# The product dt*x of a selective scan: its x operand copied by ScalarE into an idle PSUM bank

### What does this kernel compute?

```
x = x + conv_block(group_norm(x))       # layer 0, with the scan below
t = t + spectral_mix(layer_norm(t))     # layer 1
t = t + quantized_mlp(layer_norm(t))

# inside layer 0: 16 images, L = 4096, 192 channels, 16 states
xm = silu(conv1d(xm) + bias)
dt = softplus(dt_r @ dt_w + dt_b);  A = -exp(A_log)
for each position l:
    h = exp(dt_l * A) * h + (dt_l * x_l) * B_l
    y_l = sum over the 16 states of h * C_l
y = (y + xm * D) * silu(z)
```

### What was edited?

For each tile, ScalarE copies x from `xs` in SBUF to a bank of `ps_y` that holds no running sum at that time, and VectorE's product reads it there; `dt` is still read in SBUF. ScalarE has three more instructions in a run, at steps 16, 22 and 1, each behind a wait. TensorE waits for the product before it starts the next sums in that bank.

```diff
--- before.py
+++ after.py
@@ -289,6 +289,7 @@
         AX = Steps(sem("act_conv"), "xa0 xa1 xa2")
         DV = Steps(sem("dve_pre"), "keep m")
         DX = Steps(sem("dve_dtx"), "x0 x1 x2")
+        XC = Steps(sem("act_xc"), "xc0 xc1 xc2")
         PO = Steps(sem("pool_pre"), "e0 e1 l0 d0 e2 l1 d1 l2 d2")
         PEQ = Steps(sem("pe_post"), "mo0 mo1 mo2 op0 op1")
         DVQ = Steps(sem("dve_post"), "yg0 yg1 yg2")
@@ -480,6 +481,12 @@
                             if quad == 0:
 
                                 wait(pe, y_out, rr * 3 + (tile - 1))
+                                if tile == 0:
+
+                                    wait_step(pe, DX, r, "x2")
+                                if tile == 2 and pre:
+
+                                    wait_step(pe, DX, i1, "x0")
                                 if tile == 1 and post:
 
                                     wait_step(pe, ACQ, q, "ot1")
@@ -600,6 +607,10 @@
                                                    scale=a_neg[:, 2 * sv + j:2 * sv + j + 1])
                     ins.then_inc(da_ready, 1)
 
+                def copy_x(pv, tile, bank):
+
+                    nc.scalar.activation(ps_y[:, bank, :], xs[:, pv, tile, :], ACT.Copy).then_inc(XC.sem, 1)
+
                 def silu(out, in_, bias=0.0):
                     return nc.scalar.activation(out, in_, ACT.Silu, bias=bias)
 
@@ -619,6 +630,10 @@
                                 keep_states(s - 3, par)
                             elif not (isinstance(r, int) and r == 0):
                                 keep_states(UN + s - 3, 1 - par)
+                        if S and s == 1:
+
+                            wait_step(act, DX, r, "x1")
+                            copy_x(par, 2, par)
                         if pre:
                             if s == 0:
                                 wait_step(act, PC, i1, "cv2")
@@ -626,6 +641,15 @@
                                 wait_step(act, PE, i1 - 1, "z2")
                                 silu(xa[:, 1, :], bank_a).then_inc(AX.sem, 1)
                                 silu(xa[:, 2, :], bank_b).then_inc(AX.sem, 1)
+                            if s == 16:
+
+                                wait_step(act, AC, i1, "gs2")
+                                copy_x(nx, 0, par)
+                            if s == 22:
+                                if S:
+
+                                    act.wait_ge(y_out, r * 3 + 2)
+                                copy_x(nx, 1, nx)
                             if s in (1, 2):
                                 if s == 1:
                                     wait_step(act, DV, i1, "keep")
@@ -774,11 +798,12 @@
                                 wait_step(dve, AC, i1, "ex")
                                 nc.vector.tensor_scalar(xh[:, :, 0:TC], ab[:, :, :], 1.0, 1.0, ALU.add, ALU.subtract)\
                                   .then_inc(DV.sem, 1)
-                        for tile, at, mine, i, pv in ((0, 17, pre, i1, nx), (1, 22, pre, i1, nx), (2, 1, S, r, par)):
+                        for tile, at, mine, i, bank in ((0, 17, pre, i1, par), (1, 22, pre, i1, nx), (2, 1, S, r, par)):
                             if s == at and mine:
                                 wait_step(dve, PO, i, f"d{tile}")
+                                wait_step(dve, XC, i, f"xc{tile}")
                                 wait(dve, dx_stored[tile], i * 16)
-                                nc.vector.tensor_tensor(dtx[:, tile, :], dt_[:, tile, :], xs[:, pv, tile, :],
+                                nc.vector.tensor_tensor(dtx[:, tile, :], dt_[:, tile, :], ps_y[:, bank, :],
                                                         ALU.mult).then_inc(DX.sem, 1)
 
                 coef_v = coef[:, :, :, :, :, :].rearrange("c g (t k) b p j -> c (g t) k (b p j)", k=2)
```

### What did one profiled run look like?

How to read it: one execution, slowest core, us unless ns; L and a number is a source line. 1 busy time by engine, 2 the same in 40 slices (tenths; PEclk the granted TensorE clock), 3 DMA queues, 4 the chain that set the end, 5 groups by cost and what they waited for, 6 DMA issues and landing times. The chain is left out here.

```text
span 8879.2 us, 121717 instructions
## 1 busy us (share of the span) xinstructions
PE 8102.7 (91%) x30116; PEld 2862.8 (32%) x30116; DVE 7607.8 (86%) x9313; ACT 5648.0 (64%) x9816; POOL 6438.9 (73%) x3744
## 2 busy tenths in 40 slices
PE   2999999999999999999999999999869989978888
PEld 1222222222222222222222222222225445544444
DVE  4899999999999999999999999999957667768778
ACT  1667666666676667666766766676646645546666
POOL 0888888888888888888898888888955433323333
PEclk9999999999999999999999999999879999989999
DMA  6777777777777777777777777777758765465543
GB/s 147 195 193 201 195 195 196 194 201 195 195 199 201 193 193 201 198 195 189 206 205 202 200 203 197 196 201 195 201 130 197 177 184 149 142 145 116 130 110 93
DMA packets 869440, 1609.56 MB, mean 181 GB/s; under 512 B 81857, under 2 KB 247617, under 8 KB 858370
## 3 DMA queue, kind: packets, MB, share of 16 engines
q1 hardware_dynamic: 862594, 1530.05, 68.2%
q10 hardware_dynamic: 4608, 50.33, 1.4%
q0 software_dynamic: 1792, 25.17, 0.7%
HBM read 1345.18 MB, written 260.05 MB: 181 GB/s over the span
## 5 line engine op out<-in xcount | busy, mean ns | idle before, releaser
L791 POOL TENSOR_TENSOR p<-h,c_t 128x1024 f32<-128x1024 f32 x1536 | 3625.7, 2363 | 617.6 <-DVE h L755 616.1
L755 DVE TENSOR_TENSOR_SCAN h<-da,hst,ps_x 128x512 f32<-128x512 f32 x2304 | 2812.3, 1262 | 0.0
L747 DVE TENSOR_TENSOR ps_x<-ps_x,b_t 128x512 f32<-128x512 f32 x2304 | 1483.0, 689 | 419.2 <-PE ps_x L414 418.9
L414 PE MATMUL ps_pp<-xin,taps 96*128 96x512 f32 (+1 forms) x4608 | 1693.3, 606 | 28.3 <-ACT xin L704 28.3
L599 ACT ACTIVATE da<-dtb,a_neg 128x512 f32<-128x512 f32 x2304 | 1526.2, 711 | 111.2 <-DVE h L755 75.4
L414 PE MATMUL ps_x<-dtx,xsel 32*128 32x512 f32 x4608 | 1352.4, 665 | 203.3 <-DVE h L755 203.3
L791 POOL TENSOR_TENSOR dxb<-dxb,b_t 128x512 f32<-128x512 f32 x768 | 1035.0, 1348 | 138.0 <-DMA dxb<-dx_rows 137.6
L755 DVE TENSOR_TENSOR_SCAN h<-ps_x,hst,dxb 128x512 f32<-128x512 f32 x768 | 938.2, 1262 | 50.7 <-ACT ps_x L599 47.3
L599 ACT ACTIVATE ps_x<-dtb,a_neg 128x512 f32<-128x512 f32 x768 | 498.1, 683 | 725.4 <-DVE h L755 725.4
L414 PEld LDWEIGHTS ps_pp<-xin,taps 96*128 96x128 f32 (+1 forms) x4608 | 564.2, 162 | 1124.7 <-issue 1050.7
L414 PE MATMUL ps_pp<-xa,wm 128*128 128x512 f32 (+3 forms) x2048 | 774.8, 703 | 113.3 <-ACT dt L675 60.2
(11 more groups left out here) (158 smaller groups left out, 12136.4 us busy)
## 6 DMA issues: line engine op xcount, KB each, us to landing
dtb<-dt_rows SPq DMA_DIRECT2D x3072, 256.0 KB, 5.1
dxb<-dx_rows SPq DMA_DIRECT2D x768, 256.0 KB, 4.6
dt_rows<-dt SPq DMA_DIRECT2D x192, 256.0 KB, 3.3
dx_rows<-dtx SPq DMA_DIRECT2D x192, 256.0 KB, 5.1
b_xt<-in_x SPq DMA_DIRECT2D x32, 1536.0 KB, 13.0
b_dl<-delta_chunks SPq DMA_DIRECT2D x32, 1536.0 KB, 17.8
spectrum<-b_fa SPq DMA_DIRECT2D x128, 384.0 KB, 6.1
b_at<-spectrum SPq DMA_DIRECT2D x64, 768.0 KB, 8.8
```

What stands on the lines that cost most here:

```text
L414: return nc.tensor.matmul(out, lhsT, rhs, start=start, stop=stop)
L747: nc.vector.tensor_tensor(bu[:, j, :], bu[:, j, :], b_t[:, par, b, :], ALU.mult)\
L755: ins = nc.vector.tensor_tensor_scan(h[:, s % NH, j, :], decay[:, j, :], bu[:, j, :], hst[:, 2 * s + j:2 * s + j + 1], ALU.mult, ALU.add)
L791: return nc.gpsimd.tensor_tensor(out, a, b, op)
```

### What were the times without the change?

| | |
|---|---|
| time, median of 3 runs | 8941.25 us (8912.76 to 8976.92) |
| profiled execution, its own time | 8881.18 us, span 8879.2 us |
| TensorE matmul busy | 8102.7 us, 91% |
| VectorE busy | 7607.8 us, 86% |
| GpSimd busy | 6438.9 us, 73% |
| ScalarE busy | 5648.0 us, 64% |
| all products dt*x | 379.8 us in 192 instructions |

### What happened to the run time?

Change in run time: -0.39%.

| | before | after |
|---|---|---|
| median, 13 runs each | 8949.1 us (8912.76 to 8995.55) | 8928.32 us (8915.49 to 8938.3) |
| ratio, 95% interval | | 0.9961 (0.9946 to 0.9976) |
| profiled execution, its own time | 8881.18 us | 8927.69 us |
| VectorE busy, profiled execution | 7607.8 us | 7684.1 us |
| ScalarE busy | 5648.0 us | 5757.0 us |

By the ratio the changed kernel is 0.4% faster; 2.3% was forecast.

The account below looks back on a forecast made before the run. VectorE was taken to set the scan stage's pace; tile 1's 2.8 us, a little of the other tiles and TensorE's speed made 3.2 us per run, 205 us over 64 runs: 8736 us, between 8650 and 8850.

Parts of the forecast that it names:

- What bounds the stage: Scan stage: VectorE is the engine the others mostly wait for; where TensorE is ahead of it, it waits little.
- What the product costs: VectorE's `dt*x`, 192 calls: mean 1978 ns falls to 0.69 us with one operand in PSUM, removing 247 us of VectorE's time.
- What the saving is worth: Tile 1's product: nearly all of 4.58 us on the path, averaging 2.8 us; 3.2 us per run in all, 205 us.
- small additions: A little of the other tiles' savings and of TensorE's speed, taking tile 1's 2.8 us to 3.2 us per run.
- TensorE's speed: Behind TensorE's idle time at tile 1, four matmuls took 2.08 us instead of 1.13; some of this comes back.
- What is added: ScalarE: 192 copies of 0.68 us, 131 us, issued several steps ahead; neither they nor TensorE's new waits on the path.
- The way to the other side: TensorE, 91% busy, absorbs the saving and each copy delays a decay by 0.68 us: 9072 us; slower by over 1%: 0.03.

### Why was the prediction wrong?

**What bounds the stage: right.** The forecast took VectorE as the engine that the others wait for at the run's border (a run is a chunk of 512 positions, 64 in all). With the product's operand in PSUM and two small copies moved from VectorE to ScalarE the stall there was gone: TensorE's waits for scans fell from 231.9 to 0.9 us in 5000 and the kernel took 8594.63 us, against 8909.24 for the kernel before on that chip (ratio 0.9635, 0.9590 to 0.9679).

**What the product costs: right.** It was read that about 1.3 us of a call of `dt*x` is, on average, waiting for GpSimd inside the instruction, since a product of the same size with an operand in PSUM takes 689 ns. With x in PSUM all 192 took 648 to 689 ns, instead of up to 5277.

**What the saving is worth: here it failed.** The step was that nearly all of the 4.58 us that a 5.27 us product of tile 1 would save, as nothing but the next scan follows it, is on the path and so comes off the time; averaged over the runs and with small additions that made 3.2 us a run, 205 us in all. That the long product was on the path holds: in the kernel before, the 36 runs with it took 100.4 us and the others 95.4. But the wait was treated as a cost of that instruction. GpSimd has a row of products ready at that moment, and once the product `dt*x` no longer waits, the next instruction of VectorE that can be kept out is the copy of 96x12 numbers at the start of the next run. It took 5755 ns instead of 513, and in 61 runs it ended only with the last product of the row. It stops the scans, TensorE and GpSimd in the same way (4.82 us of idle time on TensorE, 4.04 before). **This is the main cause of the measured outcome: the wait was not removed but moved to the next copy.** With that copy and a smaller one moved to ScalarE the kernel went to 8594.63 us; with a copy of 128x12 numbers that has no purpose put in their place, it was back at 8913.9 us. Moving the two copies alone, without the product's operand in PSUM, gave 8910.72 us beside 8909.24 for the kernel before: then the product waits.

The stall even came more often after the change, in 61 runs instead of 36, and TensorE's waits for scans rose from 139.6 to 231.9 us in 5000. Up to the last product `dt*x` the profiled executions took 6427 us before and 6515 after, while the medians fell by 21 us. What decides in the kernel before whether a run stalls is open, and how often it stalled in the timed executions is not on record. The size was off too: with the stall really gone the kernel gained 314 us (8909.24 to 8594.63), not 205, and fell below the forecast range of 8650 to 8850.

The copy could be seen before. It took 513 ns on average for 12 numbers where the copy of one number beside it took 140. In the 36 stalled runs GpSimd had run dry when it began, and it took about 0.14 us; but in 24 others it took 0.80 to 1.23 us, so it was being kept waiting there already.

**TensorE's speed: the mechanism was right.** Some gain was added because four matmuls behind TensorE's idle time took 2.08 us instead of 1.13. In the changed kernel the granted clock was 1.00 from 3011 to 3024 us and 0.55 from 3033.4 to 3039, behind the idle stretch; 0.55 is about the lower of the two levels, 1.2 of 2.4 GHz. As the idle stretch stayed, so did this. Without the stall (small copies on ScalarE, too) the mean granted clock between 1000 and 6000 us is 0.99 instead of 0.96.

**What is added: right.** Three copies in each run, 131 us of ScalarE, were said to be off the path. They took 586 ns each, ScalarE's busy time rose by 109 us, and the kernel got no slower by it: with the three copies in each run kept and the product put back to SBUF, the kernel took 8877.87 us, ratio 0.9956 (0.9929 to 0.9982) to before. That is as much as the whole change gained (0.9961), so the 0.4% is not shown to come from the product; what it comes from stays open.

**The way to the other side.** It was written that TensorE might absorb the saving and ScalarE's copies delay the scans, for 9072 us. Neither happened: with the stall gone the kernel took 8594.63 us, with these copies in it. That the saving might be handed to another instruction of VectorE was not among the rivals, and it was the strongest of them.

### What carries over to other kernels?

When an instruction takes far longer than its size and another engine explains it, ask which instruction comes next that can be kept out in the same way; a stall is gone only when none is left before the other engine's row of work ends. Here one edit was worth 0.4% alone and the other nothing clear of the noise (ratio 0.9983, 0.9961 to 1.0005), and together they were worth 3.65%, so an edit that seems to do nothing may be the first half of one. Look for tiny copies from SBUF to SBUF on VectorE beside a busy GpSimd, and give them to ScalarE, or give them a source in PSUM. Count in how many runs a stall comes, not only how long one is: here it grew from 36 to 61.

### What did the runs show of the hardware?

- A copy of VectorE of 128x12 numbers, 5756 ns beside a busy GpSimd with its source in SBUF, took 171 ns with its source in PSUM, and 142 ns from SBUF with one number per partition. A tensor_scalar of 3x512 numbers per partition from SBUF to SBUF took 1.72 to 1.75 us every time; but GpSimd was idle when it began. In the changed kernel at 3073.21 us GpSimd began a product 0.24 us after it, which took its usual 2.38 us, so neither kept the other out. The Trainium skill, "SBUF — State Buffer", Who interferes with whom, names as contending with GpSimd instructions of VectorE with two inputs in SBUF, and copies in a mode that uses both of VectorE's port pairs; one with at most one SBUF input outside such a mode does not contend. The runs agree for the product (659 against 1990 ns), and for the copy of 12 numbers from SBUF against the one from PSUM.
- VectorE was often not let in at the next end of a GpSimd product. Of 61 long copies in the changed kernel 54 saw three or four such ends go by, and each of the 36 long products of the kernel before two. The same section of the Trainium skill says of this pair of ports that "Whoever issues first gets the shared pair for the whole instruction"; by that alone a wait would last for one product, 2.35 us at most. In the kernel before that is what 116 waits look like: all 64 products of tile 0 (1.52 us on average), the 28 short ones of tile 1 and 24 copies got in at the first end, though in 114 of them GpSimd's next product followed at once. But the 6.38 us of the copy shown is nearly three times 2.35, so the traces decide: VectorE can be passed over again and again. What makes the difference is open.
- Behind 4.8 us without work TensorE ran a stretch of 5.6 us at a granted clock of 0.55, near the lower level of 1.2 GHz; ahead of it and from 3039 us on it was 1.00.
